# First queries from raw x with a centred Wq, and the first keys split by banks, in a cross-attention and expert kernel

**Trace summary.** How to read it: one execution, slowest core, us unless ns; L and a number is a source line. 1 busy time by engine, 2 the same in 40 slices (tenths; PEclk the granted TensorE clock), 3 DMA queues, 4 the chain that set the end, 5 groups by cost and what they waited for, 6 DMA issues and landing times.

```text
span 122.6 us, 1929 instructions
## 1 busy us (share of the span) xinstructions
PE 111.4 (91%) x584; PEld 93.7 (76%) x584; DVE 88.8 (72%) x255; ACT 66.0 (54%) x145; POOL 50.5 (41%) x51
## 2 busy tenths in 40 slices
PE   5959989979999999999999998969998969999990
PEld 5739967939989889899988897848876658888850
DVE  2478967817759949595669993998999958765442
ACT  4354998378197182918593235329955265634400
POOL 2240913099946606230360240283443447466400
DMA  3999799940024000000000000000000000020002
GB/s 90 317 367 282 279 415 407 409 190 16 0 36 165 0 0 0 0 0 0 5 0 0 0 3 0 0 0 5 0 0 0 0 0 5 0 86 0 5 3 86
DMA packets 4067, 9.71 MB, mean 79 GB/s; under 512 B 852, under 2 KB 2520, under 8 KB 4056
## 3 DMA queue, kind: packets, MB, share of 16 engines
q1 hardware_dynamic: 3768, 9.45, 21.2%
q10 hardware_dynamic: 288, 0.13, 0.4%
HBM read 9.06 MB, written 0.52 MB: 78 GB/s over the span
## 4 chain that ended last, share of the span: by engine, by line
PE 55%; DVE 18%; DMA 13%; issue 5%; ACT 4%; POOL 2%; DVEq 1%; ACTq 0%; SPq 0%
PE ps_x L970 15%; DMA cT<-in_ctxT 11%; PE ps_x L954 8%; PE ps_s L900 6%; PE ps_s L902 6%; PE ps_s L901 6%; DMA x_sb<-in_x 2%; PE ps_x L1049 2%; DVE y L690 2%; PE ps_x L1070 2%; POOL rstd L367 2%; PE ps_x L1072 2%; PE ps_x L1069 2%; DVE probs L797 2%; PE ps_x L991 2%
## 5 line engine op out<-in xcount | busy, mean ns | idle before, releaser
L970 PE MATMUL ps_x<-pT,cN 128*128 128x256 f32 (+1 forms) x104 | 26.9, 381 | 0.2
L420 POOL TENSOR_TENSOR z_lo<-probs,z_hi 128x512 fp32r<-128x512 f32 x11 | 14.3, 1297 | 14.3 <-ACT z_hi L519 14.3
L970 PEld LDWEIGHTS ps_x<-pT,cN 128*128 128x128 f32 (+1 forms) x104 | 17.7, 190 | 2.0 <-issue 0.7
L954 PE MATMUL ps_x<-ident,probs 128*128 128x128 f32 (+1 forms) x104 | 16.1, 274 | 0.5 <-ACT probs L456 0.5
L646 DVE TENSOR_REDUCE chunk_max<-ps_s 128x1 f32<-128x800 f32 (+2 forms) x21 | 14.3, 706 | 2.8 <-PE ps_s L902 2.6
L797 DVE TENSOR_TENSOR probs<-probs,ps_s 128x512 f32<-128x512 f32 (+1 forms) x17 | 11.0, 654 | 6.9 <-PE ps_s L902 5.1
L456 ACT ACTIVATE probs<-ps_s,neg_max 128x800 f32<-128x800 f32 (+2 forms) x21 | 14.6, 708 | 2.3 <-DVE neg_max L652 2.2
L367 POOL TENSOR_TENSOR rstd<-vareps,neghalf 128x2 f32<-128x2 f32 (+1 forms) x7 | 6.3, 901 | 22.8 <-DVE vareps L614 22.7
L468 ACT COPY pT<-ps_x 128x512 f32<-128x512 f32 x16 | 9.4, 585 | 11.6 <-PE ps_x L954 11.5
L513 ACT ACTIVATE probs<-ps_s 128x512 f32<-128x512 f32 (+1 forms) x19 | 10.9, 578 | 8.4 <-PE ps_s L902 8.2
L900 PE MATMUL ps_s<-yT_hi,w_hi 128*128 128x512 f32 x36 | 14.8, 412 | 0.5 <-DVE probs L797 0.5
(11 more groups left out here) (128 smaller groups left out, 222.3 us busy)
## 6 DMA issues: line engine op xcount, KB each, us to landing
cN<-in_ctxN SPq DMA_DIRECT2D x4, 768.0 KB
cT<-in_ctxT SPq DMA_DIRECT2D x3, 800.5 KB, 11.4
w_raw<-in_w1T SPq DMA_DIRECT2D x1, 576.0 KB, 11.4
w_raw<-in_w3T SPq DMA_DIRECT2D x1, 576.0 KB, 12.4
w_raw<-in_w2T SPq DMA_DIRECT2D x1, 576.0 KB, 3.7
out_T<-xnT SPq DMA_DIRECT2D x4, 128.0 KB, 1.8
cT<-in_ctxT SPq DMA_DIRECT2D x1, 400.0 KB, 3.7
x_sb<-in_x SPq DMA_DIRECT2D x2, 128.0 KB, 3.3
```

What stands on the lines that cost most here:

```text
L420: nc.gpsimd.tensor_tensor(z_lo[:, k, :], z[i % Z_RING], z_hi[:, k, :].bitcast(F32), ALU.subtract).then_inc(s_zlo, 1)
L954: ins = nc.tensor.transpose(ps_t[0:rows(t), g % 2, o:o + P], probs[:, b % 2, qt, t * P:t * P + rows(t)], ident[:, :])
L970: ins = nc.tensor.matmul(ps_o[:, 0:SEQ], cN[0:r, b, t * D:(t + 1) * D], pT[0:r, g % PT_RING, n * SEQ:(n + 1) * SEQ], start=(t == 0), stop= ...
```

**Timings so far.**

| what | us |
|---|---|
| median of 3 runs | 123.57 |
| lowest and highest | 123.25, 125.37 |
| the profiled execution | 124.3 |
| its span in the profile | 122.6 |
| TensorE busy (share of the span) | 111.4 (91%) |
| VectorE busy | 88.8 (72%) |
| ScalarE busy | 66.0 (54%) |
| GpSimd busy | 50.5 (41%) |

**Computes.**

```python
def _layernorm(x, axis=-1, eps=1e-05):
    m = jnp.mean(x, axis=axis, keepdims=True)
    v = jnp.var(x, axis=axis, keepdims=True)
    return (x - m) / jnp.sqrt(v + eps)
...
        Q = jnp.einsum('bsd,ed->bse', query, Wq)
        K = jnp.einsum('bsd,ed->bse', key, Wk)
        V = jnp.einsum('bsd,ed->bse', key, Wv)
        alpha = jnp.einsum('bqd,bkd->bqk', Q, K)
        alpha = jax.nn.softmax(alpha, axis=2)
        out = jnp.einsum('bqk,bkd->bqd', alpha, V)
...
    x = x + jnp.tanh(g_xattn[0]) * _L0_xattn_ref(_layernorm(x, axis=-1), ctx_1024, L0_xattn_Wq, L0_xattn_Wk, L0_xattn_Wv)
    x = x + jnp.tanh(g_ffn[0]) * _L0_ffn_ref(_layernorm(x, axis=-1), ...)
```

**Modification.** For batches 0 and 1, x is turned as it is loaded, without normalisation. Wq is centred over its input features (its row mean subtracted), which takes the mean out of x, and the reciprocal deviation of a row becomes the scale of its exponential; the row maximum is multiplied by it first. Wk comes on the SyncE queue, in second place. The keys of batch 0 come in four loads, one for each bank, are cast bank by bank, and the rest of the last bank is taken by GpSimd. The load of x for batch 1 moves behind those keys. The orders of small steps on each engine move with that, among them the statistics of batch 1, two key casts of batch 1 between the first exponentials, and the second query's product, now behind the first tile's scores. The diff:

```diff
--- before.py
+++ after.py
@@ -70,7 +70,8 @@
 
 TURN_Y3 = 4
 LOGITS3 = TURN_Y3 + 1
-WARM = (8, 2, 1)
+WARM = (6, 1, 1, 2)
+RAW_GROUPS = 2
 
 ALU = mybir.AluOpType
 ACT = mybir.ActivationFunctionType
@@ -93,6 +94,8 @@
         x_sb = sb("x_sb", [P, TILES, D])
         wq_sb = sb("wq_sb", [P, D])
         wk_sb = sb("wk_sb", [P, D])
+        wq_sum = sb("wq_sum", [P, 1])
+        wq_mid = sb("wq_mid", [P, D])
         wv_sb = sb("wv_sb", [P, D])
         wqk = sb("wqk", [P, D])
         gates = sb("gates", [P, 2])
@@ -114,6 +117,7 @@
         pT = sb("pT", [P, PT_RING, BANK])
         chunk_max = sb("chunk_max", [P, TILES, NCH])
         neg_max = sb("neg_max", [P, TILES])
+        raw_max = sb("raw_max", [P, TILES])
         chunk_sum = sb("chunk_sum", [P, TILES, NCH])
         row_sum = sb("row_sum", [P, TILES])
         inv_sum = sb("inv_sum", [P, TILES])
@@ -176,9 +180,9 @@
         acc = [ps_o, ps_m]
 
 
-        l_wq, l_wv, l_wg, l_gate = (sem(n) for n in ("l_wq", "l_wv", "l_wg", "l_gate"))
+        l_wq, l_wk, l_wv, l_wg, l_gate = (sem(n) for n in ("l_wq", "l_wk", "l_wv", "l_wg", "l_gate"))
         l_x = [sem(f"l_x{k}") for k in range(3)]
-        l_cT_first = [sem(f"l_cT_first{k}") for k in range(NCH)]
+        l_cT_first = [sem(f"l_cT_first{k}") for k in range(BANKS)]
         l_cT = [sem(f"l_cT{k}") for k in range(BATCHES)]
         l_cN = [sem(f"l_cN{k}") for k in range(BATCHES)]
         l_w = [sem(f"l_w{k}") for k in range(3)]
@@ -189,6 +193,7 @@
         s_sel = sem("s_sel")
         s_tg = sem("s_tg")
         s_wvg = sem("s_wvg")
+        s_wqmid = sem("s_wqmid")
         s_wqk = sem("s_wqk")
         s_wqk_sb = sem("s_wqk_sb")
         s_var = sem("s_var")
@@ -201,9 +206,11 @@
         s_qlo = sem("s_qlo")
         s_cThi = sem("s_cThi")
         s_cTlo0 = sem("s_cTlo0")
+        s_cTlo0_last = sem("s_cTlo0_last")
         s_cTlo = sem("s_cTlo")
         s_score = sem("s_score")
         s_cmax = sem("s_cmax")
+        s_rawmax = sem("s_rawmax")
         s_max = sem("s_max")
         s_exp = sem("s_exp")
         s_turn = sem("s_turn")
@@ -249,6 +256,15 @@
         turned_at = (ps_t[:, 0, :], ps_m, ps_m)
         query_at = (ps_t[:, 1, :], ps_m, ps_m)
 
+        def raw_row(s):
+            return s < QT * RAW_GROUPS
+
+        def bank_cols(k):
+            return slice(k * SEG, (k + 1) * SEG if k < BANKS - 1 else KEYS)
+
+        def cThi_of(b, c):
+            return CHUNK_BANKS[c][1] + 1 if b == 0 else BANKS + NCH * (b - 1) + c + 1
+
         def group_cols(k):
             return slice(group_tiles[k][0] * P, (group_tiles[k][-1] + 1) * P)
 
@@ -319,18 +335,20 @@
                 sp.dma_start(x_sb[:, a:e, :], x[:, a * D:e * D]).then_inc(l_x[k], 16)
 
             load_x(0)
-            for c, (a, e) in enumerate(CHUNKS):
-                sp.dma_start(cT[:, 0, a:e], ctxT[0][:, a:e]).then_inc(l_cT_first[c], 16)
-                if c == 0:
-                    load_x(1)
+            sp.dma_start(wk_sb[:, :], wk).then_inc(l_wk, 16)
+            for k in range(BANKS):
+                m = bank_cols(k)
+                sp.dma_start(cT[:, 0, m], ctxT[0][:, m]).then_inc(l_cT_first[k], 16)
+            load_x(1)
             sp.dma_start(cT[:, 1, :], ctxT[1]).then_inc(l_cT[1], 16)
             load_x(2)
             for b in range(BATCHES):
                 if b >= 2:
 
-                    sp.wait_ge(s_cThi, NCH * (b - 1))
+                    sp.wait_ge(s_cThi, cThi_of(b - 2, NCH - 1))
                     if b == 2:
-                        sp.wait_ge(s_cTlo0, NCH)
+                        sp.wait_ge(s_cTlo0, BANKS - 1)
+                        sp.wait_ge(s_cTlo0_last, 1)
                     else:
                         sp.wait_ge(s_cTlo, NCH * (b - 2))
                     sp.dma_start(cT[:, b % 2, :], ctxT[b]).then_inc(l_cT[b], 16)
@@ -367,11 +385,14 @@
                 nc.gpsimd.tensor_tensor(out[:, a:b], var[:, a:b], neghalf[:, a:b], ALU.pow).then_inc(done, 1)
 
             rsqrt(vareps, rstd, group_tiles[0], s_var, 1, s_rstd)
-            rsqrt(vareps, rstd, group_tiles[1], s_var, 2, s_rstd)
+            last = bank_cols(BANKS - 1)
+            pool.wait_ge(s_cThi, BANKS)
+            nc.gpsimd.tensor_tensor(cT_lo[:, 0, last], cT[:, 0, last], cT_hi[:, 0, last].bitcast(F32),
+                                    ALU.subtract).then_inc(s_cTlo0_last, 1)
 
             def cT_low(b, c):
                 a, e = CHUNKS[c]
-                pool.wait_ge(s_cThi, NCH * b + c + 1)
+                pool.wait_ge(s_cThi, cThi_of(b, c))
                 if b >= 2:
                     pool.wait_ge(s_score, NCH * QT * (b - 1))
                 nc.gpsimd.tensor_tensor(cT_lo[:, b % 2, a:e], cT[:, b % 2, a:e],
@@ -390,6 +411,7 @@
 
             for c in range(NCH):
                 cT_low(1, c)
+            rsqrt(vareps, rstd, group_tiles[1], s_var, 2, s_rstd)
             rsqrt(vareps, rstd, group_tiles[2], s_var, 3, s_rstd)
             for c in range(NCH):
                 cT_low(2, c)
@@ -426,11 +448,15 @@
         @block.scalar
         def _(act):
             act.dma_start(wq_sb[:, :], wq).then_inc(l_wq, 16)
-            act.dma_start(wk_sb[:, :], wk).then_inc(l_wq, 16)
+
+            def cT_high0(k):
+                m = bank_cols(k)
+                act.wait_ge(l_cT_first[k], 16)
+                nc.scalar.copy(cT_hi[:, 0, m], cT[:, 0, m]).then_inc(s_cThi, 1)
 
             def cT_high(b, c):
                 a, e = CHUNKS[c]
-                act.wait_ge(l_cT_first[c] if b == 0 else l_cT[b], 16)
+                act.wait_ge(l_cT[b], 16)
                 if b >= 2:
                     act.wait_ge(s_score, NCH * QT * (b - 1))
                 nc.scalar.copy(cT_hi[:, b % 2, a:e], cT[:, b % 2, a:e]).then_inc(s_cThi, 1)
@@ -455,6 +481,7 @@
                 banks = CHUNK_BANKS[c][1] - CHUNK_BANKS[c][0] + 1
                 nc.scalar.activation(probs[:, b % 2, qt, a:e].rearrange("p (k w) -> p k w", k=banks),
                                      chunk_scores(s, c), ACT.Exp, bias=neg_max[:, s:s + 1],
+                                     scale=rstd[:, s:s + 1] if raw_row(s) else 1.0,
                                      accum_out=chunk_sum[:, s, c:c + 1]).then_inc(s_exp, 1)
 
             def move_pair(g):
@@ -491,17 +518,16 @@
                 nc.scalar.activation(expneg[:], logit_sb[:, HTILES * h:HTILES * (h + 1), :], ACT.Exp,
                                      scale=-1.0).then_inc(s_expneg, 1)
 
-            cT_high(0, 0)
+            move_x(0)
             act.wait_ge(s_wqk, 1)
             nc.scalar.copy(wqk[:, :], ps_m[:, 0:D]).then_inc(s_wqk_sb, 1)
-            move_x(0)
+            cT_high0(0)
             q_high(0)
-            cT_high(0, 1)
-            cT_high(0, 2)
+            for k in range(1, BANKS):
+                cT_high0(k)
             move_x(1)
             q_high(1)
-            for c in range(NCH):
-                cT_high(1, c)
+            cT_high(1, 0)
 
             def silu_of(i):
                 act.wait_ge(s_h1, i + 1)
@@ -547,6 +573,8 @@
                         move_o(b - 2)
                     for c in range(NCH):
                         exponential(b, qt, c)
+                        if b == 0 and qt == 0 and c + 1 < NCH:
+                            cT_high(1, c + 1)
                         if 1 + c < len(after):
                             move_pair(after[1 + c])
                     if qt == 0 and 1 <= b < BATCHES - 1:
@@ -624,16 +652,24 @@
                                                   ALU.subtract, ALU.mult)
                     ins.then_inc(s_xn, 1)
 
+            def center_wq():
+
+                dve.wait_ge(l_wq, 16)
+                link(nc.vector.tensor_reduce(wq_sum[:, :], wq_sb[:, :], AX.X, ALU.add))
+                nc.vector.scalar_tensor_tensor(out=wq_mid[:, :], in0=wq_sum[:, :].broadcast_to([P, D]),
+                                               scalar=-1.0 / D, in1=wq_sb[:, :], op0=ALU.mult,
+                                               op1=ALU.add).then_inc(s_wqmid, 1)
+
             def q_low(k):
                 dve.wait_ge(s_qhi, k + 1)
                 cols = group_cols(k)
                 nc.vector.tensor_tensor(q_lo[:, cols], query_at[k][:, 0:cols.stop - cols.start],
                                         q_hi[:, cols].bitcast(F32), ALU.subtract).then_inc(s_qlo, 1)
 
-            def cT_low0(c):
-                a, e = CHUNKS[c]
-                dve.wait_ge(s_cThi, c + 1)
-                nc.vector.tensor_tensor(cT_lo[:, 0, a:e], cT[:, 0, a:e], cT_hi[:, 0, a:e].bitcast(F32),
+            def cT_low0(k):
+                m = bank_cols(k)
+                dve.wait_ge(s_cThi, k + 1)
+                nc.vector.tensor_tensor(cT_lo[:, 0, m], cT[:, 0, m], cT_hi[:, 0, m].bitcast(F32),
                                         ALU.subtract).then_inc(s_cTlo0, 1)
 
             def w_high(k):
@@ -649,8 +685,16 @@
             def maximum(b, qt):
                 s = QT * b + qt
                 dve.wait_ge(s_cmax, NCH * (s + 1))
```

(66 more changed lines are left out.)

**After the run.** Change in run time: +0.84%.

The changed kernel takes 124.55 us (median of 16 runs) and the kernel before 123.54 us (median of 16). The ratio is 1.0084, with a 95% interval of 1.0061 to 1.0107: one microsecond slower, and just outside the stated range of 122.0 to 124.3 us.

What follows compares the result with a forecast made beforehand. The prediction took the landing of the third batch's keys, ahead of the third query, as the bound. Minus 0.8 us at the start plus 0.8 there gave nothing net; it forecast 123.2 us, range 122.0 to 124.3.

Steps and rivals of the forecast that it cites:

- The first score comes 2.0 to 2.4 us earlier: At the start, normalisation leaves the first query's chain: first score near 7.1 us instead of 9.55, 2.0 to 2.4 us earlier.
- The first turning comes 0.7 to 1.0 us earlier: The turning at 16.89 us comes 0.7 to 1.0 us earlier, limited by ScalarE's two key casts and GpSimd's 3.30 us of subtractions.
- Whatever the front gains is lost at the third query: At the third query, TensorE arrives earlier and waits longer for the third batch's keys: 0.91 becomes about 1.7 us.
- The load of those keys lands when it did, so the sum is nothing net: Third batch's key load is issued no earlier than now; minus 0.8 at the start, plus 0.8 at the third query.
- The forecast itself, 123.2 us: Whole kernel: nothing net, some tenths either way by where the load lands; 123.2 us, within 2% given 0.87.
- The way to the slower side, 124.6 us: Two added SyncE issues push the third batch's key load and everything behind it back a microsecond; no chance of its own.
- To the faster side, an earlier landing could let through up to 1.5 us: At the third query, an earlier landing of the third batch's keys gains up to 1.5 us; no chance of its own.

**Why the prediction was wrong.**

**The main cause.** The changed kernel is one microsecond slower mainly because of its loads: Wk now comes on SyncE's queue, the first keys in four loads instead of three, and x of batch 1 behind them, and the keys of the third batch come later. TensorE stands waiting 1.64 us for what follows on them, so the third query (that of batches 2 and 3) starts at 27.54 us instead of 26.53, and behind it every profiled kernel takes the same 96 us. The change and three variants of it, as ratios to the kernel before, tell the loads from the other suspect, the statistics of batch 1's x, which the change had put in front of the second tile's maxima on VectorE:

| | statistics in front of the maxima | statistics behind them |
|---|---|---|
| new loads | 1.0084 (the change) | 1.0100 |
| loads as before | 1.0036 | 1.0003 |

With the loads put back alone the kernel took 124.18 us, which gives 0.5% of the 0.84% back; worked out from the two intervals that difference is 0.5% give or take 0.4%. In the second column the loads make 1.0%, give or take 0.6%.

**The rest** is VectorE's new order. The statistics take 2.07 us in front of the maxima, 1.29 of them in one 2-element addition. Moved behind, they bring the first turning (the transposing of the first probabilities on TensorE) 0.95 us nearer to the first score, 9.34 instead of 10.29 us. At the third query 0.26 us were left of it with the old loads, because the wait for the keys came back. The medians say 0.5 us (124.18 to 123.66 us, the time before), which is within their intervals; with the new loads no gain was seen.

**How much later the keys come** is less certain than the two traces make it look. In the profiled executions they landed at 24.5 us in the changed kernel and 23.5 before. But three other profiled kernels with the new order of loads had them at 22.7, 23.4 and 23.8 us, and two others with the old order at 22.6 and 23.0. The landing of a load is recorded in sixteen parts. The first part came at 19.0 to 19.1 us with the old order and at 19.5 to 19.9 with the new one; the last, for which ScalarE waits, 3.2 to 4.7 us behind the first. So some 0.6 us go with the order of the loads, and the last part scatters by more than that.

Point by point:

- *The first score comes 2.0 to 2.4 us earlier.* Right in kind. It was 2.88 us in the profile (9.55 to 6.67), and 1.9 and 2.3 us in two other profiled kernels with the same start.
- *The first turning comes 0.7 to 1.0 us earlier.* Wrong: 16.95 us after, 16.89 before. From the first score to the turning it takes 10.28 us instead of 7.34. I named ScalarE's two casts and GpSimd's subtractions as the limit and left out that the statistics of batch 1 had moved in front of the second tile's maxima on VectorE. Those maxima start at 13.28 although the scores are done at 12.69, and they started at 13.55 before. The statistics account for 0.95 us of the 2.94. With them out of the way ScalarE ends the first tile's exponentials at 15.48 and has begun the second's at 15.38, without idling, so ScalarE's list, with the two casts, holds the turning then, as the prediction had it. The new multiplication of the maximum (0.21 us) and the exponentials with a scale (1.02 instead of 0.93 us for 800 columns) took more of it.
- *Whatever the front gains is lost at the third query, whose wait grows from 0.91 to about 1.7 us.* The wait came out at 1.64 us, but for another reason: not TensorE earlier, but the keys later. That the number fits is luck.
- *The load of those keys lands when it did, so the sum is nothing net.* This is the step that failed: the landing was put at no delay, and it was 1.0 us later in the profile. The issue did stay almost in place (10.63 against 10.51 us), and I took the landing to follow the issue. It doesn't: with the statistics moved and the new loads kept, the load was issued at 12.69 us, 2.06 us later than in the changed kernel, and landed 1.1 us earlier. What does set it is not shown. The transfers had fallen behind by 0.12 MB at 6 us and 0.43 MB at 18 us, but in the kernel just named they had fallen behind by 0.44 MB.
- *The forecast itself, 123.2 us.* By the prediction's own sum, nothing net, it should have been the 123.57 us of the kernel before. The last 0.4 us have no term.
- *The way to the slower side, 124.6 us, if the two added issues push that load back by a microsecond.* The time, 124.55 us, and the later landing came out. That it was the two issues is not shown: this load's own issue was only 0.12 us later. The prediction had "no earlier than now" for the issue and no reason why the landing should stay; this case deserved more than a rival's place.
- *To the faster side, an earlier landing could let through up to 1.5 us.* It did not. With the keys' load moved ahead of the two weight loads, they landed some 4 us earlier and were cast 2.3 to 2.6 us earlier, and nothing was gained: 1.0002 on the kernel before, 1.0127 on the changed one. VectorE's normalising for the third query then runs into GpSimd's subtraction. That the changed kernel was 1.4 us the slower of these two, with no wait for keys in either, shows that its order of computing costs time by itself there.

Not shown: which edit of the loads costs how much, Wk's queue, the fourth key load or the place of batch 1's x, and why the transfers fall behind most between 12 and 18 us (280 to 295 GB/s in the four profiled kernels with the new order and this load in its place, 338 to 341 in the three with the old), long after the edits. None was tried by itself. The Trainium skill, page "DMA: Bandwidth & Descriptors", section "Issuing engines are not separate DMA queues", says that starting transfers from several engines only saves the issuing sequencer's time, usually small beside the transfer. The trace agrees on the size: Wk's issue took 0.42 us and its landing came 2.3 us after the issue. Whether two such issues can make a later load land later, no run shows.

**What to carry to other kernels.**

A gain at the start of a kernel is worth only what passes the next fixed arrival. Find that arrival first, and ask of every edit to the loads whether it moves that arrival; that the load is issued when it was is no answer. One profiled execution sizes a landing badly: compare several kernels with the same loads. When two chains end within a microsecond at the same instruction, undoing one shows only the distance to the other: here both had to be undone to get back to the time before.

**What the runs showed of the hardware.**

A short VectorE operation can be held for the whole of a GpSimd instruction that is under way. The 128x2 addition that takes 0.17 us elsewhere took 1.29 us when it started at 12.07, with a GpSimd subtraction of 1.60 us running since 11.75; both ended within 0.02 us of each other (13.36 and 13.35). A normalising of 128x128 took 1.97 us instead of 0.34 beside a subtraction that started within 0.01 us of it (23.11 and 23.12) and ended 0.1 us before it. The Trainium skill, page "SBUF — State Buffer", section "Who interferes with whom", says that an operation of this kind can enter a mode in which it shares a pair of ports with GpSimd, and that whichever of the two issues first has the pair for its whole instruction while the other is blocked; the first of these traces agrees, with the numbers above, though no run shows which mode the operation was in. The maxima, read from PSUM at 12.25 beside the same subtraction, were not slowed: 1601 columns took 1.96 us, and with GpSimd idle, at 22.74 in the changed kernel, 1200 columns took 1.47 us, the same time a column.

A load's issue can itself be slow: the one for the third batch's keys held SyncE for 2.64 us in the changed kernel and 1.74 us before, where most others took 0.3 to 0.7. In the run with batch 1's statistics moved and the new loads kept, the load ahead of it took 2.63 us instead and this one was issued only at 12.69, yet the keys were cast from 23.39: when that load was issued said little about when it landed.
